# An edge-attention layer of a single-core GNN and FFN stack, changed throughout: a pair's sums leave PSUM in one VectorE operation, and the second pass of gathers multiplies plain float32

**Profiler page.** One profiled execution on the slowest core, in us unless ns is written; L12 is line 12 of the kernel. 1 busy time (PEld: TensorE's weight loads), 2 busy tenths in 40 slices (PEclk: granted clock), 3 DMA queues, 4 the chain that ended last, 5 costly groups with the idle time before them and its releaser, 6 DMA issues. The chain is left out here.

```text
span 5172.7 us, 53926 instructions
## 1 busy us (share of the span) xinstructions
PE 3595.7 (70%) x15494; PEld 2474.7 (48%) x15494; DVE 2832.5 (55%) x5620; ACT 972.9 (19%) x1292; POOL 1144.1 (22%) x1098
## 2 busy tenths in 40 slices
PE   1417656544079999999992998768914688854883
PEld 1215545522067777777770333334912442343773
DVE  4047775575876555555652775653755417523542
ACT  1011111124322222222220002111202100012441
POOL 4744436700037300000001440000000007402101
PEclk8657775566589999999996999889956699966986
DMA  2035432410012322222215882110110117415663
GB/s 71 3 87 124 117 75 71 127 34 1 4 49 76 101 76 83 76 83 76 86 60 169 272 274 79 56 41 13 36 38 0 51 35 202 115 40 145 221 209 134
DMA packets 207796, 467.11 MB, mean 90 GB/s; under 512 B 51386, under 2 KB 59898, under 8 KB 207460
## 3 DMA queue, kind: packets, MB, share of 16 engines
q0 software_dynamic: 96528, 223.90, 15.7%
q1 hardware_dynamic: 111057, 240.46, 14.1%
HBM read 376.31 MB, written 87.75 MB: 90 GB/s over the span
## 5 line engine op out<-in xcount | busy, mean ns | idle before, releaser
L2146 PE MATMUL l_ps<-l_w_low,l_left_high 128*125 128x512 f32 x1600 | 664.0, 415 | 0.0
L2146 PE MATMUL l_ps<-l_w_high,l_left_high 128*125 128x512 f32 x1600 | 649.5, 406 | 8.7 <-DVE l_left_low L2167 8.7
L2146 PE MATMUL l_ps<-l_w_high,l_left_low 128*125 128x512 f32 x1600 | 653.0, 408 | 0.0
L2167 DVE TENSOR_TENSOR l_left_low<-l_XT,l_left_high 128x1000 fp32r<-128x1000 f32 x200 | 240.2, 1201 | 485.1 <-ACT l_left_high L2085 484.0
L2227 PE MATMUL l_sum_ps<-l_g,l_onehot 128*125 128x512 f32 x672 | 319.1, 613 | 103.7 <-DVE l_onehot L2220 98.9
L2146 PEld LDWEIGHTS l_ps<-l_w_low,l_left_high 128*125 128x125 f32 x1600 | 298.7, 187 | 85.5 <-issue 0.6
L2146 PEld LDWEIGHTS l_ps<-l_w_high,l_left_high 128*125 128x125 f32 x1600 | 299.0, 187 | 81.7 <-DVE l_left_low L2167 9.1
L2146 PEld LDWEIGHTS l_ps<-l_w_high,l_left_low 128*125 128x125 f32 x1600 | 298.9, 187 | 70.9
L2103 ACT ACTIVATE l_out<-l_ps 125x512 f32<-125x512 f32 x200 | 119.8, 599 | 918.4 <-PE l_ps L2146 911.9
L2227 PEld LDWEIGHTS l_sum_ps<-l_g,l_onehot 128*125 128x125 f32 x672 | 113.0, 187 | 309.4 <-DVE l_U L2233 109.5
L2233 DVE TENSOR_TENSOR l_U<-l_U,l_sum_ps 125x1024 f32 x168 | 205.1, 1221 | 76.9 <-PE l_sum_ps L2227 76.2
(11 more groups left out here) (660 smaller groups left out, 7462.1 us busy)
## 6 DMA issues: line engine op xcount, KB each, us to landing
Y<-l_out SPq DMA_DIRECT2D x200, 250.0 KB
f_w<-in_L_ffn_w_dram SPq DMA_DIRECT2D x24, 2048.0 KB, 8.5
l_w<-in_L_gnn_weight_dram SPq DMA_DIRECT2D x16, 2048.0 KB, 10.3
f_results<-f_y SPq DMA_DIRECT2D x24, 500.0 KB
X<-in_x_dram SPq DMA_DIRECT2D x2, 5000.0 KB
pair_count<-pairs_counts POOLq DMA_DIRECT2D x5, 1220.7 KB, 17.2
l_counts<-pair_count SPq DMA_DIRECT2D x10, 610.4 KB
f_b<-in_L_ffn_b_dram SPq DMA_DIRECT2D x12, 500.0 KB
```

The costliest lines, as they stand in the source:

```text
L2146: last = pe.matmul(ps[u][:, :], a, b, start=m == 0, stop=m == len(todo) - 1)
L2167: dve.tensor_tensor(left_low[:, u, :, :], XT[:, :, (i * 2 + u) * R:(i * 2 + u + 1) * R], left_high[:, u, :, :].bitcast(F32), ALU.subtract) ...
```

**Old kernel.**

| | us |
|---|---|
| time before, median of three runs (5164.13 to 5180.1) | 5166.41 |
| the profiled execution: its time, its span | 5174.81, 5172.7 |

**Computes.**

```python
x = x * rsqrt(mean(x**2) + EPS) * rms_w          # x is the layer-normed input
x = x @ W_down                                    # 1024 -> 256
src, dst = edges and one self loop per node
xl, xr = (x @ Wl).reshape(n, 4, 64), (x @ Wr).reshape(n, 4, 64)
msg = xl[src] + xr[dst]
act = where(msg > 0, msg, 0.2 * msg)
e = einsum('ehd,hd->eh', act, att)
m = segment_max(e, dst)
p = exp(e - m[dst])
alpha = p / (segment_sum(p, dst)[dst] + 1e-16)
out = segment_sum(alpha[..., None] * xl[src], dst).reshape(n, 256) @ W_up
```

**Change tried.**

- Tables: only the left rows carry linear score terms (the right ones are the same for all edges of a node, and drop out of the softmax). They are gathered in 8 columns behind the two halves and added to the score by VectorE, four tiles at a time, instead of passing through TensorE. The order on VectorE is changed, and ScalarE no longer waits for it.
- First pass: PSUM holds two pairs of tiles; one VectorE operation empties a pair, with relu and weight; the copy of four score columns is gone. The ring of gathered rows grows from 8 to 12, and its slots come free after the scores instead of after the matmuls.
- At the end of the first pass GpSimd issues the first 20 gathers of the second.
- Second pass: the maximum is taken for each tile, over the tiles of its group, by two scans instead of ten masked reductions; the node maxima follow between the tiles. ScalarE's high half and VectorE's low half are gone, and TensorE multiplies plain float32 in two matmuls a tile instead of four fp32r ones. The chunks of weights are 12, 36, 40, 40 and 40 tiles instead of four of 42.
- Close: the counts go out in one transfer inside the second pass's block instead of ten behind it.

```diff
     HD = HID // H
-    W = HID + H
...
+        RING = 20
...
+            pool.indirect_dma_start(g2[:, j % RING, :], None, xl,
+                                    bass.IndirectOffsetOnAxis(ap=K.by_dst[:, j, SRC:SRC + 1], axis=0)
+                                    ).then_inc(gathered2[j % RING], 16)
+
...
-                        dve.tensor_tensor(flat3(work[:, :, :, :]), flat3(LR[:, :, :, 0:HID]), spread(att_fifth, 2 * T), ALU.mult)
-                        dve.drain()
-                        dve.tensor_reduce(flat3(LR[:, :, :, HID:W]), flat3(work[:, :, :, :]).rearrange("p n (h d) -> p n h d", h=H),
-                                          AX.X, ALU.add)
-                        dve.drain()
-                        dve.nop().then_inc(summed, 1)
...
+                        dve.tensor_tensor(z, LR[:, :, 0, :], spread(att_fifth), ALU.mult)
+                        dve.drain()
+                        dve.tensor_reduce(linear[:, :, :], by_head, AX.X, ALU.add)
+                        dve.drain()
                         dve.wait_ge(tops_set, 1)
-                        dve.tensor_tensor(left_halves[:, :, 1, :], LR[:, :, 0, :], left_halves[:, :, 0, :].bitcast(F32), ALU.subtract
+                        linear_high, linear_low = left_halves[:, :, 2 * HID:2 * HID + H], left_halves[:, :, 2 * HID + H:W]
+                        dve.tensor_copy(linear_high, linear[:, :, :])
+                        dve.drain()
+                        dve.tensor_tensor(linear_low, linear[:, :, :], linear_high.bitcast(F32), ALU.subtract)
+                        dve.tensor_tensor(left_halves[:, :, HID:2 * HID], LR[:, :, 0, :], left_halves[:, :, 0:HID].bitcast(F32), ALU.subtract
...
+                        dve.tensor_tensor(z, LR[:, :, 0, :], LR[:, :, 1, :], ALU.add)
+                        dve.drain()
+                        dve.scalar_tensor_tensor(out=z, in0=z, scalar=0.0, in1=spread(att_rest), op0=ALU.max, op1=ALU.mult)
+                        dve.drain()
+                        dve.tensor_reduce(e_self[:, :, :], by_head, AX.X, ALU.add)
+                        dve.drain()
+                        dve.tensor_tensor(e_self[:, :, :], e_self[:, :, :], linear[:, :, :], ALU.add)
...
-                        act.wait_ge(summed, 1)
-                        act.activation(left_halves[:, :, 0, :], LR[:, :, 0, :], ACT.Copy)
+                        act.activation(left_halves[:, :, 0:HID], LR[:, :, 0, :], ACT.Copy)
                         act.activation(right_halves[:, :, 0, :], LR[:, :, 1, :], ACT.Copy).then_inc(tops_set, 1)
...
-                        sp.dma_start(rows_of(xl_halves).bitcast(F32), left_halves[:, :, :, :].rearrange("p t s c -> p t (s c)").bitcast(F32)).then_inc(tables_out, 16)
+                        sp.dma_start(rows_of(xl), LR[:, :, 0, :]).then_inc(tables_out, 16)
+                        sp.wait_ge(summed, 1)
+                        sp.dma_start(rows_of(xl_halves).bitcast(F32), left_halves[:, :, :].bitcast(F32)).then_inc(tables_out, 16)
...
+                G = 12
+                g = sb3("g", [SLOT, G, W], F32R)
...
-                ps_z = [s3.enter_context(nc.psum_tensor(f"l0_z_ps{u}", [SLOT, 512], F32)) for u in range(2)]
+                ps_z = [s3.enter_context(nc.psum_tensor(f"l0_z_ps{u}", [SLOT, 2, HID], F32)) for u in range(2)]
...
                         for j in range(NT):
-                            if j >= LANES:
-                                pool.wait_ge(z_done, j - LANES + 1)
-                            pool.indirect_dma_start(g[:, j % LANES, :, :].rearrange("p s c -> p (s c)"), None, xl_halves,
+                            if j >= G:
+                                pool.wait_ge(scored, (j - G) // 4 + 1)
+                            pool.indirect_dma_start(g[:, j % G, :], None, xl_halves,
                                                     bass.IndirectOffsetOnAxis(ap=K.by_dst[:, j, SRC:SRC + 1], axis=0)
...
+                        for j in range(RING):
+                            fetch(pool, j)
...
                                                    "sort_edges clamps each packed number to the node tiles there are")
-                            if j >= 2:
-                                pe.wait_ge(z_taken, j - 1)
+                            if j % 2 == 0 and j >= 4:
+                                pe.wait_ge(z_taken, j // 2 - 1)
                             pe.wait_ge(hot_taken, j // 4 + 1)
-                            out = ps_z[j % 2][:, 0:W]
+                            out = ps_z[j // 2 % 2][:, j % 2, :]
...
 
                         def weigh(m):
                             w = rel[:, m % 2 * 2:m % 2 * 2 + 2, :]
-                            for j in (2 * m, 2 * m + 1):
-                                dve.wait_ge(z_done, j + 1)
-                                dve.scalar_tensor_tensor(out=rel[:, j % 4, :], in0=ps_z[j % 2][:, 0:HID], scalar=0.0, in1=att_rest[:, :],
-                                                         op0=ALU.max, op1=ALU.mult)
-                                dve.tensor_copy(score[:, j, :], ps_z[j % 2][:, HID:W]).then_inc(z_taken, 1)
+                            dve.wait_ge(z_done, 2 * m + 2)
...
+                                                     op0=ALU.max, op1=ALU.mult).then_inc(z_taken, 1)
                             dve.drain()
-                            dve.tensor_reduce(red[:, :, :], w.rearrange("p n (h d) -> p n h d", h=H), AX.X, ALU.add)
-                            dve.drain()
-                            s = score[:, 2 * m:2 * m + 2, :]
-                            dve.tensor_tensor(s, s, red[:, :, :], ALU.add)
+                            dve.tensor_reduce(score[:, 2 * m:2 * m + 2, :], w.rearrange("p n (h d) -> p n h d", h=H), AX.X, ALU.add)
+                            if m % 2:
+                                four = score[:, 2 * m - 2:2 * m + 2, :]
+                                for n in range(2):
+                                    dve.drain()
+                                    last = dve.tensor_tensor(four, four, g[:, (2 * m - 2) % G:(2 * m - 2) % G + 4,
+                                                                           2 * HID + n * H:2 * HID + (n + 1) * H].bitcast(F32), ALU.add)
+                                last.then_inc(scored, 1)
 
                         def split_scores(o):
...
+                        before, after = joins[:, 0, :, :], joins[:, 1, :, :]
+                        groups = K.tile_group[:, :].unsqueeze(1).broadcast_to([R, H, NT])
+                        dve.tensor_tensor(before[:, :, 1:NT], groups[:, :, 1:NT], groups[:, :, 0:NT - 1], ALU.not_equal)
+                        dve.memset(before[:, :, 0:1], 1.0)
+                        dve.drain()
+                        dve.tensor_scalar(before, before, -FAR, None, ALU.mult)
...
+            SLOTS = 4
+            hot, right = sb3("hot", [SLOT, SLOTS, 4, R]), sb3("right", [SLOT, SLOTS, 4, HID])
+            few = sb3("few", [SLOT, NT, H + NR])
...
+                    for j in range(RING, NT):
+                        pool.wait_ge(weighed, j // 4 - RING // 4 + 1)
+                        fetch(pool, j)
...
-                            pe.wait_ge(halved, q + 1)
...
-                        pe.matmul(acc_b, lhs, right_high[:, q % 3, j % 4, :], start=False, stop=False, skip_group_check=True)
-                        pe.matmul(acc_b, lhs, right_low[:, q % 3, j % 4, :], start=False, stop=False, skip_group_check=True)
-                        pe.matmul(few_b, lhs, few[:, j, :], start=False, stop=False, skip_group_check=True)
-                        last = pe.matmul(few_b[:, 0:H], lhs, few_low[:, j, :], start=False, stop=False, skip_group_check=True)
+                            pe.wait_ge(weighed, q + 1)
...
+                        lhs = hot[:, q % SLOTS, j % 4, :]
+                        pe.matmul(ps_acc[:, ds(b, 1), :].rearrange("p a c -> p (a c)"), lhs, right[:, q % SLOTS, j % 4, :],
+                                  start=False, stop=False, skip_group_check=True)
+                        last = pe.matmul(few_of[:, ds(b, 1), :].rearrange("p a c -> p (a c)"), lhs, few[:, j, :],
+                                         start=False, stop=False, skip_group_check=True)
...
+                    ahead = CUTS[2] + 8
+                    for j in range(ahead):
...
+                    sp.wait_ge(counts_set, 1)
+                    sp.dma_start(K.inv_count.rearrange("(t p r) a -> p t (r a)", p=R, r=NR), inv_count[:, :, :]).then_inc(counts_out, 16)
...
-                        act.activation(right_high[:, q % 3, :, :], right[:, q % 3, :, :], ACT.Copy).then_inc(topped, 1)
...
-                    for b in range(T):
-                        dve.tensor_scalar(elsewhere[:, :], K.tile_group[:, :], float(b), -FAR, ALU.not_equal, ALU.mult)
-                        dve.drain()
-                        dve.tensor_tensor(lifted[:, :, :], tops[:, :, :], elsewhere[:, :].unsqueeze(2).broadcast_to([R, NT, H]), ALU.add)
-                        dve.drain()
```

(124 more changed lines are left out.)

151 lines of the change are left out of this document (48 added, 103 removed).

**After the run.** The kernel now needs 1.2% less time.

The changed kernel took 5107.48 us (median of four runs, 5104.51 to 5113.79) beside 5172.06 us before (four runs). The ratio is 0.9876, with a 95% interval of 0.9860 to 0.9891, so the kernel is 1.2% faster. Its profiled execution spans 5102.7 us, against 5172.7 us.

A forecast was written before the change was run, and what follows sets the result against it. It took VectorE and TensorE waiting in turn to bound the first pass, GpSimd's gathers the second. Minus 13, plus 11, minus 54, minus 7 gave minus 63 us: 5103 us, 5062 to 5133 us 8 times in 10.

The forecast's parts named there:

- The pace of the gathers: Second pass: GpSimd's gathers set the pace, 1.15 us plus some 0.5 us of issue before, 1.5 us each after.
- The second pass's size: Second pass: 148 gathers at 1.5 us, with start and end 237 us, where 291 us stood: minus 54 us.
- The start and the end together: Second pass: what is added to the gathers' 222 us to make 237 us, put at 15 us.
- TensorE's plain products: Second pass: they cost more, but 256 columns and the small product stay under GpSimd's pace.
- The danger named: Second pass: TensorE at half clock, 1.7 us a tile, 54 us lost; with costlier joined evictions 5199 us; slower 0.04.
- The 0.61 us a record: Second pass: 512 columns of TensorE's plain products take two records of 0.61 us at most.
- The first pass: First pass: joined eviction behind the wait, about 0.69 us for 0.42 and 0.15 us; 0.1 us a pair, plus 11 us.
- The join masks: First pass: the joins, counted on top of 0.1 us a pair within the plus 11 us; put at 2 to 3 us.
- The tables and the close: Tables: split table's copy issued some 13 us earlier, minus 13 us; close: ten transfers and a block fewer, minus 7 us.

**Why the prediction was right on the whole, and where its terms were off.**

**The main cause.** The kernel is 65 us faster (5172.06 to 5107.48 us, ratio 0.9876) because the second pass, whose pace is GpSimd's issue of one gather after another, needs 35 us less up to its first weighted tile, has 8 fewer gathers left from there, and issues each faster. From its first instruction to its last product the second pass took 303 us before (743.8 to 1047.2 us) and 233 us after (757.0 to 990.3 us). Three kernels, each with one part undone, show the parts. With the ten node maxima and the self loops' exponentials ahead of the first weighted tile, the time up to that tile was 51.9 us instead of 19.8 us and the kernel took 5140.06 us. With the fp32r halves put back in the second pass it took 5121.40 us, and the stretch of the weighting 222.7 us instead of 208.9 us. With no gather issued ahead it took 5119.29 us, and that stretch 219.1 us. The shorter first chunk of weights (12 tiles for 42) was not undone by itself.

**The pace of the gathers: right that it sets the pass, each a little too slow.** The prediction took the second pass to be bound by GpSimd, at 1.15 us of work and some 0.5 us of issue a gather before, and at 1.5 us in all after. Over the weighting it was 1.53 us before (238 us for 156) and 1.41 us after (209 us for 148). The 0.5 us of issue was a misreading: two gathers lie 0.30 us apart, and of the 82 us of such idle time before, 34.1 us were one pause ahead of the pass's first gather. Once the weighting had begun, GpSimd's idle time beyond the 0.30 us was 3 us in all before and 1 us after, so nothing else held it.

The mean gather fell from 1151 to 1070 ns, though its median stayed at 953 and 954 ns: a few gathers are much longer. Which ones is seen from what VectorE does when a gather starts. Before, in the weighting, 72 of 156 gathers started beside no VectorE operation with two operands in SBUF, and none of them took over 1.02 us. Of the 84 others 41 took over 1.1 us, and each of these ended 0.82 to 0.83 us after the end of the operation that ran when it started, a weighting product, a subtraction or, twice, the comparison that makes the one-hot rows. In the changed kernel it is 83 of 148 (none over 0.99 us), and of the 65 others 32 were long, by the same rule. One in the changed kernel with a free one behind it, and VectorE's product:

```profile
849.01 1.75 POOL L1066 DMA_INDIRECT l0b_g<-xl,by_dst  x1 [0.30 <-issue]
851.06 0.95 POOL L1066 DMA_INDIRECT l0b_g<-xl,by_dst  x1 [0.30 <-issue]
```

```profile
848.71 1.23 DVE L1449 TENSOR_TENSOR l0b_right<-l0b_g,l_score 128x1024 f32<-128x1024 f32 x1 [4.01 <-DMA l0b_g<-xl,by_dst]
```

And one before, which starts 0.08 us after a subtraction:

```profile
801.83 1.22 DVE L1447 TENSOR_TENSOR l0b_right_low<-l0b_right,l0b_right_high 128x1024 fp32r<-128x1024 f32 x1
801.91 1.97 POOL L1319 DMA_INDIRECT l0b_g<-xl,by_dst  x1 [0.30 <-DVE l0b_right L1440]
```

The first is 0.8 us longer than a free one and ends 0.82 us after the product; the second is 1.0 us longer and ends 0.83 us after the subtraction. The Trainium skill, in "SBUF — State Buffer", section "Who interferes with whom", says that a VectorE instruction with two SBUF inputs contends with a GpSimd instruction that reads SBUF, and that the later one is blocked. This trace agrees for the gather that comes second. For the product that comes second it shows no such block: the 32 products that started during a gather in the changed kernel took 1.23 us at most.

Beyond 0.95 us each, the gathers of the weighting took 32.5 us in all before and 17.4 us after. With the halves put back it was 30.5 us, and 13.0 of the 13.1 us more fell on gathers that started during one of VectorE's subtractions. So of the parts that came back it is VectorE's subtraction of 1.22 us for each four tiles that made the gathers longer, and not ScalarE's copy or TensorE's products, although VectorE was idle for 40% of that stretch before (142 busy of 238 us) and its time was not on the path. Of the 15.1 us between the kernel before and after, 8.3 us fell on gathers that started in subtractions. Those that started in products lost 22.8 us before and 13.8 us after; why the products held them less is not shown.

**The second pass's size: too small, 54 us for 70 us.** The mechanism was right, two terms were not. The pass before was put at 291 us and was 303 us: it was counted from GpSimd's first gather to just behind the last one, but VectorE's maxima begin 2.5 us earlier, and the last weighting, its halves and its products follow (9.9 us from the last weighting to VectorE's next instruction, 4.6 us now). And the pace was put 0.09 us a gather too slow, 13 us in 148. The start and the end together, put at 15 us, were 24 us, which took 9 us of that back.

**TensorE's plain products: right that they fit.** In the weighting TensorE was busy 164 of 209 us, and it waited 51 us for VectorE's weighted rows. The danger named was 1.7 us a tile at the half clock. Such a tile took 1.27 us there (979 to 985.5 us, granted clock 0.50) and 0.67 us at the full clock, both under the 1.38 us from gather to gather, so by these numbers the half clock alone could not have lost the gain. The 0.61 us a record, called the most, was the mean of a group.

**The first pass: right in sign, too small, 11 us for 24 us.** The prediction said that joining two evictions puts the even tile's behind a wait that had hidden it, and took 0.1 us a pair. That mechanism held. The step that failed is the size: it set the joined operation of 0.69 us against 0.42 us and the copy's 0.15 us. From the end of the wait to the reduction the traces show 0.78 us after and 0.58 us before: the copy had run mostly in the gap that VectorE keeps between the eviction and the reduction, so its removal gave 0.06 us (0.52 us with two evictions and no copy). 0.20 us times 84 pairs are 17 us, where the prediction had 8. The join masks, put at 2 to 3 us, took VectorE 2.4 us, but moved the pass's first reduction by 0.2 us only (7.6 to 7.8 us behind the pass's start), as they ran beside a wait. With two evictions put back (and the copy still gone) the first pass took 381 us, against 404 to 410 us in the four profiles with the joined one and 387 us before. The kernel then took 5089.43 us, ratio 0.9846: 18 us less than with the joined one. With 16 slots for gathered rows instead of 12 the joined pass took 403.5 us, so the slots' later release is not the reason. VectorE's busy time over the whole first pass did fall (284 to 269 us), and the pass became longer: the saving fell into VectorE's own waits.

The other 6 or 7 of the 24 us go with TensorE's clock. From the end of VectorE's maximum to the odd tile's eviction it was 1.28 to 1.30 us at the full clock and 2.17 to 2.18 us at half of it, in both kernels. The granted clock over the pass was 0.75 before and 0.70 after, so a tenth more of the pass ran at half the clock; an estimate from these numbers is 84 rounds times 0.1 times 0.89 us, some 7 us. A profile with the joined eviction and nearly the clock of before (the kernel with no gather issued ahead; both 0.75 between 360 and 725 us) took 404.1 us, 17.5 us over the pass before. What lowered the clock in the others is not shown.

**The tables and the close: 13 and 7 us, measured 10.6 and 7.** The copy of the split table was issued 14.7 us earlier, but took 27.9 us to the first pass's start instead of 23.8 us. It now comes behind the plain table's copy, whose packets ran until 324.0 us: its own first packet is at 323.2 us, 4.4 us after its issue. Before, the plain copy had ended at 324.4 us, and the split one's first packet came 0.8 us after its issue. The prediction left this queueing out. From VectorE's first instruction behind the last product to the next layer's matmul the close took 23.1 us (1047.15 to 1070.20 us) and now 16.2 us (990.33 to 1006.49 us).

That the total came within 5 us of the forecast (5107.48 for 5103 us) was luck: the two misses in size had opposite signs, 16 us too little gained in the second pass, 13 us too little lost in the first.

**What to carry to other kernels.**

Where two engines wait for each other in turn, count only what lies behind the wait: fewer, larger operations lose when the first half had been hidden in it, however much busy time they save. Where GpSimd's gathers set the pace, write the pass as their number times their pace, and look at the mean beside the median: a gather that starts during a VectorE operation with two SBUF operands is held until that operation ends, so VectorE's idle time is no proof that its work is free. Work ahead of a ring's first release costs its full time; between the tiles of a pass bound elsewhere it cost next to nothing here.

**What was not expected of the hardware.**

In the weighting of the second pass TensorE was granted 0.50 of its clock, its lower level of 1.2 GHz, in every profile with fp32r halves (busy 148 of 238 us before, 145 of 223 us with the halves put back), and 0.61 to 0.68 on average with plain float32 (busy 162 to 178 of 208 to 219 us), so a part of the time at 2.4 GHz. In the changed kernel the last four tiles ran at 0.67 us a tile, against 0.85 us with halves at the half clock. It cost or gave nothing in this pass, as the gathers set its pace, except for its last four tiles.
